# The last image's pyramid with its three levels a group of channels apart on each engine

## What was changed

For groups 24 to 31, those of the last image, the lags of the later stages are larger. The earlier images keep theirs.

| stage | engine | lag before | lag after, last image |
|---|---|---|---|
| `rows1`, two halves | TensorE | 3, 4 | 3, 4 |
| `first_out` | ScalarE | 5 | 5 |
| `odd_rows` | VectorE | 6 | 7 |
| `low2` | TensorE | 6 | 8 |
| `second_out` | ScalarE | 7 | 10 |
| `low3` | TensorE | 7 | 12 |
| `third_out` | ScalarE | 8 | 13 |
| `left`, two halves | ScalarE | 4, 6 | 7, 8 |
| `pyramid_add` | VectorE | 11 | 12 |

```diff
-        STEPS = 41 + 4 * 8 * B + 11
-
-        def group_at(step, lag):
-            m = step - lag - 41
-            return m // 4 if m >= 0 and m % 4 == 0 and m // 4 < 8 * B else None
+        STEPS = 41 + 4 * (8 * B - 1) + 15
+
+        def group_at(step, lag, last_lag):
+
+            for at, first, end in ((lag, 0, 8 * (B - 1)), (last_lag, 8 * (B - 1), 8 * B)):
+                m = step - at - 41
+                if m >= 0 and m % 4 == 0 and first <= m // 4 < end:
+                    return m // 4
+            return None
...
                 for half in range(2):
-                    m = group_at(n, 3 + half)
+                    m = group_at(n, 3 + half, 3 + half)
                     if m is not None:
                         rows1(m, half)
-                m = group_at(n, 6)
+                m = group_at(n, 6, 8)
                 if m is not None:
                     low2(m)
...
-                m = group_at(n, 7)
+                m = group_at(n, 7, 12)
                 if m is not None:
                     low3(m)
...
-                for lag, stage in ((5, first_out), (7, second_out), (8, third_out)):
-                    m = group_at(n, lag)
+                for lag, last_lag, stage in ((5, 5, first_out), (7, 10, second_out), (8, 13, third_out)):
+                    m = group_at(n, lag, last_lag)
                     if m is not None:
                         stage(m)
                 for half in range(2):
-                    m = group_at(n, 4 + 2 * half)
+                    m = group_at(n, 4 + 2 * half, 7 + half)
                     if m is not None:
                         left(m, half)
...
-                for lag, stage in ((0, columns_start), (1, columns_end), (2, right), (6, odd_rows), (11, pyramid_add)):
-                    m = group_at(n, lag)
+                for lag, last_lag, stage in ((0, 0, columns_start), (1, 1, columns_end), (2, 2, right), (6, 7, odd_rows), (11, 12, pyramid_add)):
+                    m = group_at(n, lag, last_lag)
                     if m is not None:
                         stage(m)
```

## The computation

```python
x = x + _L0_conv_ref(_gn(x), L0_conv_weight, L0_conv_bias)   # 3x3 convolution
x = x + _L1_conv_ref(_gn(x), coeff_real, coeff_imag, proj)   # spectral convolution
x = x + _L2_conv_ref(_gn(x))                                 # 17x17 box filter
x = x + _L3_conv_ref(_gn(x))                                 # wavelet pyramid

def _wavelet_pyramid(x, levels=3):
    result = x
    for level in range(levels):
        sh, sw = (H // 2 ** level, W // 2 ** level)
        temp = result[:, :, :sh, :sw]
        approx = conv(temp, K, padding='SAME')    # K = outer([.25, .5, .25])
        down = approx[:, :, ::2, ::2]
        result = result.at[:, :, :sh // 2, :sw // 2].set(down)
    return result
```

## The kernel as it stood

| what | value |
|---|---|
| time, median of 3 runs | 1171.81 us |
| the profiled execution: its time, its span | 1173.42 us, 1171.6 us |
| granted TensorE clock, mean of the span | 0.979 |
| span from 1110 to 1130 us: PE, DVE, ACT busy | 14.64, 18.44, 10.35 us |
| span from 1130 to 1150 us: PE, DVE, ACT busy | 13.47, 16.12, 13.50 us |
| 1123.7 to 1160.5 us: L1219 (`odd_rows`), mean of one | 423 ns |
| same stretch: L774 and L775 (`third_out`), mean of one | 267 and 268 ns |
| same stretch: L782 (`left`), two for each group, mean of one | 803 ns |

### One profiled run, no edit

One profiled execution on the slowest core, in us unless ns is written; L12 is line 12 of the kernel. 1 busy time (PEld: TensorE's weight loads), 2 busy tenths in 40 slices (PEclk: granted clock), 3 DMA queues, 4 the chain that ended last, 5 costly groups with the idle time before them and its releaser, 6 DMA issues. The chain is left out here.

```text
span 1171.6 us, 28650 instructions
## 1 busy us (share of the span) xinstructions
PE 1053.2 (90%) x11604; PEld 954.6 (81%) x11604; DVE 948.2 (81%) x2189; ACT 623.1 (53%) x1263; POOL 319.4 (27%) x213
## 2 busy tenths in 40 slices
PE   0699989999999989999989799999998999899675
PEld 0699989999999989999977688777777777777553
DVE  8478857877688847985768688899999999999985
ACT  5323353325423353212545477767777777777665
POOL 0344013430344013440122344432332332233000
PEclk9999999999999989999999799999999999899999
DMA  9565078614774078600001500002443444441244
GB/s 388 213 235 184 1 294 336 224 48 201 299 256 146 13 295 323 229 0 1 1 1 62 227 2 1 1 1 80 134 132 124 144 145 145 145 145 73 109 179 180
DMA packets 27454, 167.43 MB, mean 143 GB/s; under 512 B 3168, under 2 KB 3296, under 8 KB 11872
## 3 DMA queue, kind: packets, MB, share of 16 engines
q1 hardware_dynamic: 23904, 141.04, 33.2%
q10 hardware_dynamic: 3456, 25.17, 5.2%
HBM read 107.47 MB, written 58.72 MB: 142 GB/s over the span
## 5 line engine op out<-in xcount | busy, mean ns | idle before, releaser
L387 PE MATMUL ps<-Whi,conv_mem 128*128 128x128 f16 x2048 | 345.2, 220 | 8.0 <-POOL conv_mem L816 8.0
L388 PE MATMUL ps<-Wlo,conv_mem 128*128 128x128 f16 x2048 | 345.2, 220 | 0.0
L389 PE MATMUL ps<-Whi,conv_mem 128*128 128x128 f16 x2048 | 345.1, 220 | 0.0
L836 POOL TENSOR_TENSOR conv_mem<-x,conv_mem 128x512 f16<-128x512 f32 x128 | 148.6, 1161 | 311.6 <-ACT conv_mem L732 311.6
L387 PEld LDWEIGHTS ps<-Whi,conv_mem 128*128 128x128 f16 x2048 | 201.2, 98 | 8.6 <-POOL conv_mem L816 5.7
L388 PEld LDWEIGHTS ps<-Wlo,conv_mem 128*128 128x128 f16 x2048 | 201.2, 98 | 0.0
L389 PEld LDWEIGHTS ps<-Whi,conv_mem 128*128 128x128 f16 x2048 | 201.2, 98 | 0.0
L816 POOL TENSOR_TENSOR conv_mem<-conv_mem 128x1161 f16<-128x1161 f32 x32 | 74.3, 2322 | 252.8 <-ACT conv_mem L645 252.8
L533 PE MATMUL ps<-cst,work 128*128 128x256 f32 x512 | 137.8, 393 | 0.0
L545 PE MATMUL ps<-boxm,conv_mem 128*128 128x256 f16 x1024 | 133.2, 273 | 0.0
L952 DVE SCALAR_TENSOR_TENSOR x<-ps,small,x 128x1024 f32<-128x1024 f32 x64 | 82.2, 1284 | 57.1 <-PE ps L389 56.8
(11 more groups left out here) (215 smaller groups left out, 1925.2 us busy)
## 6 DMA issues: line engine op xcount, KB each, us to landing
x<-x_pairs SPq DMA_DIRECT2D x32, 1024.0 KB, 6.5
out<-x SPq DMA_DIRECT2D x32, 1024.0 KB, 5.2
x_dram<-x ACTq DMA_DIRECT2D x24, 1024.0 KB, 7.0
x<-x_dram SPq DMA_DIRECT2D x24, 1024.0 KB, 6.5
conv_mem<-x_blocks SPq DMA_DIRECT2D x32, 580.5 KB, 3.8
work<-x_blocks SPq DMA_DIRECT2D x32, 580.5 KB, 3.8
x<-coeff SPq DMA_DIRECT2D x8, 1024.0 KB, 6.1
cst<-const SPq DMA_DIRECT2D x1, 1290.0 KB, 21.9
```

The source lines that it names most:

```text
L387: mm(o, xh, Whi[:, d, :], start=d == 0, stop=False)
L388: mm(o, xh, Wlo[:, d, :], start=False, stop=False)
L389: last = mm(o, xl, Whi[:, d, :], start=False, stop=d == 3)
L836: gp.tensor_tensor(xlo[n % 4].rearrange("p r w -> p (r w)"), X[1 - n // C % 2][:, n % C, :, :].rearrange("p r w -> p (r w)"), xhi[n % 4].r ...
```

## Measured

Run time went up by 1.3%.

| | before | after |
|---|---|---|
| time, median of 4 runs | 1171.71 us | 1186.34 us (1185.36 to 1190.17) |
| ratio to before, 95% interval | | 1.0131 [1.0107, 1.0154] |
| the profiled execution: its time, its span | 1173.42, 1171.6 us | 1185.36, 1183.6 us |
| granted TensorE clock, mean of the span | 0.979 | 0.973 |

The change makes the kernel 1.3% slower.

The account below looks back on a forecast made before the run. The prediction took a loop over TensorE, ScalarE and VectorE, 7.3 us a turn, to bound the last image's groups: five turns add 5.7 us, the drain saves 2.1, so +3.6 us gives 1175.4 us, range 1172.8 to 1177.4.

Parts of the forecast that it names:

- The new loop: Last image's groups: rows1, low2, low3, third_out, pyramid_add and columns_end in series, 7.3 us a turn against 6.14 before.
- the outcome if this loop did not bind: Last image: groups go at VectorE's 5.4 us, five turns save 3.7 us, the drain 2.1; faster by over 0.2%: 0.08.
- TensorE's terms: Matmuls in one turn: rows1 two halves of 0.88 us, low2 3 x 0.45, low3 3 x 0.24.
- The drain: Work behind columns_end(31), to the store: 16 us instead of 18.1.
- The sum: Last part of the kernel: five turns +5.7 us, drain -2.1, together +3.6 us.

## Review

### Why the prediction missed

The main cause of the measured loss: the new order closes a loop over three engines in which TensorE has to stand still for about 3.2 us in every turn, and its clock falls to half in that wait or just behind it, so that the matmuls that follow take up to twice as long. With TensorE kept at work through the wait and nothing else altered, the kernel took 1177.66 us (1.0037 of before) instead of 1186.34 us (1.0131). So the new order with the clock held costs about 0.4%, and the lower clock about 0.9%.

Point by point:

- **The new loop: right, and its length too.** The prediction said that in every turn rows1, low2 and low3 of three groups, then third_out, pyramid_add and columns_end stand one behind the other, because pyramid_add was put ahead of the columns_end that the next rows1 needs, and gave 7.3 us as their sum. Its terms add up to 7.39 us, and five turns of that would be +6.25 us over before and not +5.7; that the slip brought the sum nearer to the measured turn is luck. The first turn at full clock took 7.19 us, and all five took 7.2 us where the clock was held up. The terms that came out smaller were columns_end, 1.22 us instead of 1.31, and third_out with its handovers, 0.61 instead of 0.70. With pyramid_add moved behind columns_end and right the loop was gone: a turn took 5.28 us, VectorE's own work, and the kernel 1165.65 us, 0.7% faster than before the change. The prediction had named 1166 us, at 5.4 us a turn, as the outcome if this loop did not bind; in the changed kernel it does bind.
- **TensorE's terms, "rows1, two halves of 0.88; low2, 3 x 0.45": the step that failed.** These are durations at the full clock, 2.4 GHz, from a kernel whose TensorE waited for 1.5 us at most in this stretch. In the changed kernel it waits for 3.16 us ahead of rows1 (1123.77 to 1126.93 us), and the next rows1 took 3.78 us instead of 1.99, and each part of low2 0.85 instead of 0.45: the lower level, 1.2 GHz. The mean granted clock was 0.67 in the second and third turn, which took 10.1 and 10.2 us. The five turns took 44.9 us, against 36.0 with TensorE kept at work, so 8.9 us that the sum didn't have. The wait itself was in the prediction's numbers: a turn of 7.3 us holds 4.1 us of matmuls. What it would do to the clock was never asked.
- **The drain, the work behind the last of the five turns, forecast at 16 us instead of 18.1: right but for the clock.** It took 19.0 us, of which rows1 of group 31 at 3.78 us is 1.8 over, and low2 of group 30 at 2.4 instead of 1.35 us another 1.05; without these it is 16.2 us. With the wait filled it took 16.6 us, and with pyramid_add moved 16.1 us.
- **The sum.** From the end of columns_end of group 26, where the five turns begin, to the end of the span it was 48.8 us before and 63.9 us after, so +15.1: the loop 36.0 - 30.7 = +5.3, the clock in the turns +8.9, the drain +0.9. Forecast were +5.7, 0 and -2.1, together +3.6. With the wait filled the same stretch is 52.6 us, +3.8: close to the forecast sum, with the clock held; the other 11.3 us are the clock's. The direction and the loop were right; the clock was missing, and the forecast was a quarter of the measured loss.

The Trainium skill, in "TensorE: Matmul & The Clock Gate", section "HAM oscillation — how this bites in real kernels", describes a kernel whose short bursts of matmuls alternate with waits, so that every burst starts at the half clock. The trace here agrees with that picture: behind a wait of 3.16 us rows1 took 3.78 us instead of 1.99. The difference is that the wait here is for VectorE and not for a transfer.

### What to carry to other kernels

When stages are spread over more groups, write down each engine's new order of one turn and look for a loop: an old group's last stage (here pyramid_add(m-2)) put ahead of a new group's first (columns_end(m+1)) ties the end of the pipe to its beginning, and the turn is then the sum round that loop (7.2 us here, where VectorE's own work is 5.3). Old groups' stages go behind whatever the next group's first matmuls wait for; one number moved so was worth 2% of this kernel. And where a sum gives TensorE a new wait of some us in every turn, price its matmuls at the lower clock as well, and let the range reach that time. Here rows1 at 3.78 and low2 at 2.5 us instead of 1.99 and 1.35 would have given an estimate of up to 10.1 us a turn; measured were 7.2 to 10.2.

### What the runs showed of the hardware

- The fall of the clock can cost more than the longer loop that brings it. The loop added about 1.1 us a turn (7.2 instead of 6.1 us); with a wait of about 3.2 us in it, four of the five turns took 8.6 to 10.2 us. Putting 2.75 us of matmuls whose results nobody reads into that wait brought the kernel from 1.0131 to 1.0037 of the one before.
- It is not the longest wait alone that goes with a fall. With low3 ahead of rows1, TensorE's longest wait between 1120 and 1126.5 us was 1.32 us, and rows1 at 1126.50 us still took 3.25 us instead of 2.01, at a mean clock of 0.77 for that turn; the next three turns with waits as long ran at 1.00 (from 1133.8 to 1151.9 us). Why this one turn and not the others fell, no run here settles.
- The clock need not fall while TensorE waits. In the changed kernel it stayed at 1.00 through the wait from 1152.7 to 1155.8 us and fell between 1156.6 and 1157.2 us, with rows1 under way (2.74 us instead of 1.99). In the turn with low3 ahead of rows1 it was 1.00 from 1126.8 to 1127.1 us and 0.50 from 1127.1 to 1127.4 us, again in the middle of rows1.
- ScalarE's and VectorE's instructions kept their durations throughout (in each of the five kernels VectorE was busy for 5.1 to 5.2 us in a turn that holds all its stages); only TensorE's stretched.
